# Last tile of a four-block graph network: second half by quarters, then block by block, with epsilon inside the root

### What does this kernel compute?

```python
h = relu(layernorm(x)); x = x + attention(h)             # 16 heads, edges as a mask
h = relu(layernorm(x)); x = x + gcn(h)                   # 1024 -> 1500 -> 1024
h = relu(layernorm(x)); x = x + sage(h)                  # two layers: h @ W_self + mean @ W_neigh + b
h = relu(layernorm(x)); x = x + (h @ W.T + bias)         # W: 1024 x 1024, filled by scatter-add
# layernorm(x) = (x - mean(x)) / sqrt(var(x) + 1e-5), over the 1024 features
```

### What was edited?

Epsilon becomes the bias of the root on ScalarE, and the VectorE addition after the aggregation goes, in all four norms. The shift (minus mean times reciprocal) is made only for tiles that ScalarE normalises; VectorE's tiles use (x - mean) * reciprocal. For the last tile: what the first four steps of W_self left for its second half is added to x early; the last four steps run as two quarters of 256 columns into banks 2 and 3; statistics are taken by four quarters; the 384 columns are normalised as 128 and 256, and transposed, rectified, split and multiplied in blocks of 128. The add of tile 1's output, which stood ahead of the last split, now stands behind it.

```diff
-        LAST_TURN, LAST_OUT = (6, 0, 2), (7, 1, 3)
+        LAST_TURN, LAST_OUT, END_TURN = (6, 0), (7, 1, 3), (2, 6, 0)
+        END_SELF = (2, 3)
...
+            eng.memset(eps[:, :], EPS).then_inc(eps_up, 1)
...
-                wait_normed(eng, 3, t)
+                wait_normed(eng, 3, t if t < NT - 1 else NT)
...
                 eng.wait_ge(var_up, n + 1)
-                eng.activation(rstd[:, t:t + 1], mv[:, t, 1:2], ACT.Sqrt).then_inc(std_up, 1)
+                eng.activation(rstd[:, t:t + 1], mv[:, t, 1:2], ACT.Sqrt, bias=eps[:, 0:1]).then_inc(std_up, 1)
...
-                eng.wait_ge(t_up, 2 * KT + t + 1)
-                eng.activation(a_t[0][:, 0:NT, t * P:(t + 1) * P], last_turn(t), ACT.Relu).then_inc(t_hi, 1)
+                if t < NT - 1:
+                    eng.wait_ge(t_up, 2 * KT + t + 1)
+                    eng.activation(a_t[0][:, 0:NT, t * P:(t + 1) * P], last_turn(t), ACT.Relu).then_inc(t_hi, 1)
+            for k in range(NT):
+                eng.wait_ge(t_up, 2 * KT + NT + k)
+                eng.activation(a_t[0][:, k, (NT - 1) * P:NT * P], ps[:, END_TURN[k], 0:P], ACT.Relu).then_inc(t_hi, 1)
...
             def variance(t, seen, parts=HALF):
                 eng.wait_ge(stats_up, seen)
-                link(eng.bn_aggr(mv[:, t, :], stats[:, t, 0:parts, :].rearrange("p a b -> p (a b)")))
-                eng.tensor_scalar(mv[:, t, 1:2], mv[:, t, 1:2], EPS, None, ALU.add).then_inc(var_up, 1)
+                eng.bn_aggr(mv[:, t, :], stats[:, t, 0:parts, :].rearrange("p a b -> p (a b)")).then_inc(var_up, 1)
 
             def coefs(n, t, by=None):
 
                 eng.wait_ge(std_up, n * NT + t + 1)
                 r = rstd[:, t:t + 1]
-                link(eng.reciprocal(r, r))
+                last = eng.reciprocal(r, r)
                 if by is not None:
-                    link(eng.tensor_tensor(r, r, by[:, t:t + 1], ALU.mult))
-                eng.tensor_scalar(nshift[:, t:t + 1], mv[:, t, 0:1], r, -1.0, ALU.mult, ALU.mult).then_inc(coef_up, 1)
+                    link(last)
+                    last = eng.tensor_tensor(r, r, by[:, t:t + 1], ALU.mult)
+                if t < NORM_ACT[n]:
+                    link(last)
+                    last = eng.tensor_scalar(nshift[:, t:t + 1], mv[:, t, 0:1], r, -1.0, ALU.mult, ALU.mult)
+                last.then_inc(coef_up, 1)
 
             def norm_tile(n, t, by=None):
 
                 coefs(n, t, by)
                 eng.wait_ge(coef_up, n * NT + t + 1)
-                eng.tensor_scalar(normed(n, t), x_cols(n, t), rstd[:, t:t + 1], nshift[:, t:t + 1],
-                                  ALU.mult, ALU.add).then_inc(normed_dve, 1)
+                eng.tensor_scalar(normed(n, t), x_cols(n, t), mv[:, t, 0:1], rstd[:, t:t + 1],
+                                  ALU.subtract, ALU.mult).then_inc(normed_dve, 1)
...
+            def add_quarters(t):
+                for half in range(HALF):
+                    for q in range(HALF):
+                        b = t * HALF + half + half * q
+                        if half or not q:
+                            eng.wait_ge(s_up, b + 1)
+                            c = slice(half * BANK + half * q * PAIR, (BANK if not half else BANK + (q + 1) * PAIR))
+                            bank = END_SELF[q] if half else 2 * t
+                            eng.tensor_tensor(x_sb[:, t, c], ps[:, bank, 0:c.stop - c.start], x_sb[:, t, c],
+                                              ALU.add).then_inc(s_added, 1)
+                            eng.wait_ge(s_added, b + 1)
+                        part_stats(t, half * HALF + q, PAIR)
+                    if not half:
+                        last_lo(t - 1)
+                variance(t, NT * (2 * HALF + PAIRS) + t * HALF + PAIRS, PAIRS)
+
+            def end_lo_(k):
+                eng.wait_ge(t_hi, 2 * KT + NT + k)
+                cols = slice((NT - 1) * P, NT * P)
+                eng.scalar_tensor_tensor(a_t[1][:, k, cols], ps[:, END_TURN[k], 0:P], 0.0, as32(a_t[0][:, k, cols]),
+                                         ALU.max, ALU.subtract).then_inc(t_lo, 1)
...
             add_self(0, 0)
+            eng.wait_ge(w_used, U_S1 + RESIDENT)
+            link(eng.tensor_tensor(x_sb[:, NT - 1, BANK:F], ps[:, NT * HALF - 1, :], x_sb[:, NT - 1, BANK:F], ALU.add))
             add_self(0, 1)
             coefs(3, 0)
             add_self(1, 0)
             add_self(1, 1)
             coefs(3, 1)
             last_lo(0)
-            add_self(2, 0)
-            last_lo(1)
-            add_self(2, 1)
+            add_quarters(2)
             coefs(3, 2)
             eng.wait_ge(coef_up, 3 * NT + 3)
-            eng.tensor_scalar(tmp_n[:, 2, 0:N], x_sb[:, 2, 0:N], rstd[:, 2:3], nshift[:, 2:3], ALU.mult,
-                              ALU.add).then_inc(normed_dve, 1)
+            for c in (slice(0, P), slice(P, N)):
+                eng.tensor_scalar(tmp_n[:, 2, c], x_sb[:, 2, c], mv[:, 2, 0:1], rstd[:, 2:3], ALU.subtract,
+                                  ALU.mult).then_inc(normed_dve, 1)
             last_add(0)
+            for k in range(NT):
+                end_lo_(k)
             last_add(1)
-            last_lo(2)
             last_add(2)
...
+            def self_quarters(t, half):
+                for q in range(2):
+                    c = half * BANK + q * PAIR
+                    eng.wait_ge(s_added, HALF * (t - 1) + q + 1)
+                    for k in range(RESIDENT, KT):
+                        u = U_S1 + k
+                        eng.wait_ge(w_lo, u + 1)
+                        mm = mm3(ps[:, END_SELF[q], 0:PAIR], [a[:, k, t * P:(t + 1) * P] for a in k2],
+                                 [b[:, u % SLOTS, c:c + PAIR] for b in (ring_hi, ring_lo)], k == RESIDENT, k == KT - 1)
+                    mm.then_inc(s_up, 1)
...
+            def turn_end():
+                eng.wait_ge(s_added, HALF * NT + 1)
+                for k in range(NT):
+                    wait_normed(eng, 3, NT - 1 + (k > 0))
+                    eng.transpose(ps[:, END_TURN[k], 0:P], tmp_n[:, NT - 1, k * P:(k + 1) * P],
+                                  ident[:, :]).then_inc(t_up, 1)
+
+            def end_layer(t):
+                cols = slice(t * P, (t + 1) * P)
+                acc = ps[:, LAST_OUT[t], 0:N]
+                for k in range(NT):
+                    eng.wait_ge(t_hi, 2 * KT + t + k + 1)
+                    eng.matmul(acc, a_t[0][:, k, cols], b_t[0][:, k, :], start=k == 0, stop=False)
+                    eng.matmul(acc, a_t[0][:, k, cols], b_t[1][:, k, :], start=False, stop=False)
+                for k in range(NT):
+                    eng.wait_ge(t_lo, 2 * KT + t + k + 1)
+                    mm = eng.matmul(acc, a_t[1][:, k, cols], b_t[0][:, k, :], start=False, stop=k == NT - 1)
+                mm.then_inc(f_up, 1)
...
             turn_last(0)
             self_block(2, 0)
             turn_last(1)
-            self_block(2, 1)
+            self_quarters(2, 1)
             last_layer(0)
             last_layer(1)
-            turn_last(2)
-            last_layer(2)
+            turn_end()
+            end_layer(2)
```

More of the change, by code:

```diff
@@ L105, in gnn_stack @@
         part = sb("part", [P, 1])
+        eps = sb("eps", [P, 1])
         ps = ctx.enter_context(nc.psum_tensor("ps", [P, 8, BANK], F32))
@@ L257, in gnn_stack @@
         stats_up = sem("stats_up")
+        eps_up = sem("eps_up")
         var_up = sem("var_up")
@@ L582, in first_tiles_hi @@
                             eng.wait_ge(var_up, NT + t + 2)
-                            eng.activation(rstd[:, t + 1:t + 2], mv[:, t + 1, 1:2], ACT.Sqrt).then_inc(std_up, 1)
+                            eng.activation(rstd[:, t + 1:t + 2], mv[:, t + 1, 1:2], ACT.Sqrt, bias=eps[:, 0:1]).then_inc(std_up, 1)
             def norms_hi(n, dst):
@@ L595, in turn_hi @@
                     eng.activation(dst[0][:, k:k + 1, :], ps[:, b:b + 1, 0:N], ACT.Relu).then_inc(t_hi, 1)
+            eng.wait_ge(eps_up, 1)
             eng.wait_ge(consts, 1)
@@ L1551, in _ @@
                                  [b[:, u % SLOTS, half * BANK:(half + 1) * BANK] for b in (ring_hi, ring_lo)],
-                                 k == 0, False)
+                                 k == 0, k == RESIDENT - 1 and half * NT + t == HALF * NT - 1)
                 mm.then_inc(w_used, 1)
```

### What did one profiled run look like?

One profiled execution on the slowest core, in us unless ns is written; L12 is line 12 of the kernel. 1 busy time (PEld: TensorE's weight loads), 2 busy tenths in 40 slices (PEclk: granted clock), 3 DMA queues, 4 the chain that ended last, 5 costly groups with the idle time before them and its releaser, 6 DMA issues.

```text
span 619.4 us, 9423 instructions
## 1 busy us (share of the span) xinstructions
PE 586.3 (95%) x3474; PEld 543.1 (88%) x3474; DVE 409.2 (66%) x776; ACT 270.2 (44%) x450; POOL 207.3 (33%) x217
## 2 busy tenths in 40 slices
PE   2799999999999999998999999999989999999996
PEld 1799999999998997776999999888879999888885
DVE  5899997677677677997877754423787333535454
ACT  3433225333345347998325645422365333524211
POOL 4138888866169983667001000000020000000013
PEclk9899999999999999999999999999989999999999
DMA  9996666689993685000546345534151444453002
GB/s 234 395 198 117 117 112 131 131 186 234 244 193 112 115 131 96 1 1 1 97 108 151 89 126 169 171 112 125 59 103 40 130 137 137 133 178 126 6 16 87
DMA packets 107932, 78.24 MB, mean 126 GB/s; under 512 B 46329, under 2 KB 101476, under 8 KB 107504
## 3 DMA queue, kind: packets, MB, share of 16 engines
q1 hardware_dynamic: 95872, 62.21, 37.7%
q0 software_dynamic: 11808, 15.42, 13.5%
q10 hardware_dynamic: 208, 0.03, 0.0%
HBM read 70.68 MB, written 6.96 MB: 125 GB/s over the span
## 4 chain that ended last, share of the span: by engine, by line
PE 79%; DVE 10%; ACT 6%; issue 2%; DMA 1%; POOL 0%; SPq 0%; DVEq 0%; ACTq 0%
PE ps L1226 24%; PE ps L1227 24%; PE ps L1228 24%; DVE b_lo L974 2%; ACT b_hi L670 2%; PE ps L1429 1%; DMA x_sb<-in_x_dram 1%; DVE stats L831 1%; DVE a_lo L871 1%; PE ps L1263 1%; PE ps L1499 1%; DVE x_sb L1140 1%; ACT tmp L663 1%; DVE b_lo L1131 1%; DVE ring_lo L827 1%
## 5 line engine op out<-in xcount | busy, mean ns | idle before, releaser
L1226 PE MATMUL ps<-a_hi,ring_hi 128*128 128x384 f32 (+1 forms) x352 | 119.2, 339 | 0.7 <-ACT idx L619 0.5
L1227 PE MATMUL ps<-a_hi,ring_lo 128*128 128x384 f32 (+1 forms) x352 | 118.4, 336 | 0.0
L1228 PE MATMUL ps<-a_lo,ring_hi 128*128 128x384 f32 (+1 forms) x352 | 118.3, 336 | 0.0
L825 DVE TENSOR_TENSOR ring_lo<-raw,ring_hi 128x1024 fp32r<-128x1024 f32 (+2 forms) x56 | 67.2, 1218 | 54.6 <-ACT ring_hi L544 54.6
L446 POOL DMA_INDIRECT cells<-rows,place x48 | 74.9, 1560 | 32.9 <-DVE rows L933 18.6
L544 ACT ACTIVATE ring_hi<-raw 128x1024 fp32r<-128x1024 f32 (+2 forms) x56 | 57.5, 1047 | 58.5 <-PE ps L1228 58.5
L827 DVE TENSOR_TENSOR ring_lo<-ps,ring_hi 128x1024 fp32r<-128x1024 f32 x56 | 67.4, 1204 | 5.8 <-ACT ring_hi L549 5.7
L818 DVE STREAM_TRANSPOSE ps<-raw 128x1024 f32<-128x1024 f32 x56 | 70.0, 1252 | 0.3
L1226 PEld LDWEIGHTS ps<-a_hi,ring_hi 128*128 128x128 f32 (+1 forms) x352 | 66.3, 188 | 1.3 <-ACT idx L619 0.6
L1228 PEld LDWEIGHTS ps<-a_lo,ring_hi 128*128 128x128 f32 (+1 forms) x352 | 66.4, 189 | 0.1
L1227 PEld LDWEIGHTS ps<-a_hi,ring_lo 128*128 128x128 f32 (+1 forms) x352 | 66.3, 188 | 0.1
(11 more groups left out here) (232 smaller groups left out, 1262.4 us busy)
## 6 DMA issues: line engine op xcount, KB each, us to landing
raw<-in_L_gnn_W_dram SPq DMA_DIRECT2D x22, 512.0 KB, 3.8
raw<-in_L_gnn_W_self_dram SPq DMA_DIRECT2D x16, 512.0 KB, 4.7
raw<-in_L_gnn_W_neigh_dram SPq DMA_DIRECT2D x16, 512.0 KB, 4.6
cells<-d_act POOLq DMA_DIRECT2D x3, 1729.5 KB, 9.5
raw<-in_L_gnn_wq_dram SPq DMA_DIRECT2D x32, 128.0 KB, 6.1
raw<-in_L_gnn_wiq_dram SPq DMA_DIRECT2D x32, 128.0 KB, 4.6
raw<-in_L_gnn_wk_dram SPq DMA_DIRECT2D x32, 128.0 KB, 2.7
raw<-in_L_gnn_wik_dram SPq DMA_DIRECT2D x32, 128.0 KB, 3.1
```

Source lines behind the costliest of these rows:

```text
L825: eng.tensor_tensor(d, r, as32(h), ALU.subtract).then_inc(w_lo, 1)
L1226: eng.matmul(out_, l[0], r[0], start=first, stop=False)
L1227: eng.matmul(out_, l[1], r[0], start=False, stop=False)
L1228: return eng.matmul(out_, l[0], r[1], start=False, stop=last)
```

### How fast was the old version?

| what | before |
|---|---|
| median time | 620.86 us |
| the profiled execution: its time, its span | 621.23 us, 619.4 us |
| TensorE busy, mean granted clock | 586.3 us (95%), 0.993 |
| VectorE / ScalarE / GpSimd busy | 409.2 / 270.2 / 207.3 us |
| one epsilon addition (L836), one shift (L845), 12 of each | 153 ns, 214 ns |
| one pass of a 512-column self product, in the chain at 605.5 to 608.1 | 0.23 us |
| chain that ended last, by engine | TensorE 79%, VectorE 10%, ScalarE 6% |

### What was expected?

The prediction took TensorE to bound the kernel at the end. Blocks 0.9 us plus epsilon and shift 1.3, less 0.12 for the quarters, made about 2.1 us: 618.8 us, range 617.7 to 619.9.

### What happened to the run time?

Run time stayed within half a per cent, down by 0.42%.

The changed kernel takes 618.41 us, the median of 6 runs (617.58 to 619.69), against 621.03 for the kernel before in the same session: a ratio of 0.9958, 95% interval 0.9945 to 0.997, so 1.9 to 3.4 us less. The profiled execution took 619.69 us with a span of 617.8, the longest of the six; its granted clock is 0.989 where three of the others have 0.997.

What follows compares the result with a forecast made beforehand.

Steps and rivals of the forecast that it cites:

- The prediction's step for this: In the norms: epsilon in the root saves 0.15 us from every tile, the shift 0.21 from every third; 1.3 us counted.
- The third norm: Epsilon and the shift lie on the chain in the third normalisation; 0.35 us counted.
- The second norm: Epsilon and the shift lie on the chain in the second normalisation; 0.5 us counted.
- TensorE's wait for tile 1 at the end: In the last normalisation TensorE waits 0.28 us for tile 1; 0.25 us counted from epsilon and the shift.
- what lies on the path comes after: After the last tile's transposes: blocks of 128 end the last product about 1.3 us earlier; 0.9 us counted.
- the 0.9 us counted for the blocks: Last tile's tail: ReLU, subtraction and products overlap in blocks of 128; 0.9 us gain, allowing for queued stores.
- The shorter statistics buy little, the quarters cost 0.12 us: Last tile's second half: TensorE still has tiles 0 and 1's last layer; 24 products take 2.88 us against 2.76.
- The rival, that three stores close together queue: At the end: last store queues, tail's gain is lost, small savings swallowed; 621.0 us, no change; within 0.2% chance 0.12.

### Why the prediction had the right time and half the wrong reason

The prediction was 618.8 us (617.7 to 619.9): 0.9 us from the last tile's tail in blocks, 1.3 us from epsilon in the root and the missing shift, less 0.12 for the quarters. The measured time is 618.41 us, which lies in the range. By the stretches of the traces the blocks gave nothing, the norms 1.9 us instead of 1.3, and the rest of the last tile's change gained 0.16 us where 0.12 was to be lost: 2.06 us where 2.08 was forecast. That the sum fits is luck, as its terms are wrong both ways.

**The main cause of the gain is the shorter string of small operations in the norms.** With epsilon in the root and no shift for VectorE's tiles, and all else as before, the kernel took 0.9978 of the time before (0.9965 to 0.9991), and its trace gives 1.9 us of the 2.0 us that the stretches of the changed kernel's trace add up to (by the timed runs these edits alone are worth 0.6 to 2.2 us and the whole change 1.9 to 3.4, too coarse to fix the share). The prediction's step for this was right, but its sizes were not:

- The third norm gave 0.95 us, not 0.35; from its first add to the first product behind it, all six traces with epsilon in the root take 12.69 or 12.70 us, the two without it 13.64 and 13.65. There VectorE runs the adds, statistics and coefficients of all three tiles as one string, so all three epsilon additions and the one shift add up on it: from its first add to the end of tile 2's normalisation it is 0.80 us shorter (11.84 to 11.04). The rows are VectorE's timeline there, before and after, from tile 1's and tile 2's statistics to tile 2's normalisation.

```profile
449.61 0.21 DVE L835 BATCH_NORM_AGGREGATE mv<-stats 128x2 f32<-128x12 f32 x1
449.85 0.15 DVE L836 TENSOR_SCALAR mv<-mv 128x1 f32<-128x1 f32 x1
449.92 0.74 DVE L1140 SCALAR_TENSOR_TENSOR x_sb<-ps,col_isd,x_sb 128x512 f32<-128x512 f32 x1
...
453.79 0.16 DVE L842 RECIPROCAL rstd<-rstd 128x1 f32<-128x1 f32 x1 [0.27 <-ACT rstd L555]
453.98 0.21 DVE L845 TENSOR_SCALAR nshift<-mv,rstd 128x1 f32<-128x1 f32 x1
454.23 0.81 DVE L851 TENSOR_SCALAR tmp<-x_sb,rstd,nshift 128x1024 f32<-128x1024 f32 x1
```

```profile
449.37 0.21 DVE L844 BATCH_NORM_AGGREGATE mv<-stats 128x2 f32<-128x12 f32 x1
449.49 0.70 DVE L1152 SCALAR_TENSOR_TENSOR x_sb<-ps,col_isd,x_sb 128x512 f32<-128x512 f32 x1
...
453.22 0.17 DVE L850 RECIPROCAL rstd<-rstd 128x1 f32<-128x1 f32 x1 [0.36 <-ACT rstd L559]
453.42 0.81 DVE L863 TENSOR_SCALAR tmp<-x_sb,mv,rstd 128x1024 f32<-128x1024 f32 x1
```

  From the aggregate to the next add it takes 0.31 us before and 0.12 after, so one epsilon addition with its wait holds VectorE for 0.19 us; the shift and its wait cost 0.24 (0.44 from reciprocal to normalisation, now 0.20). Both traces start this string at the same time, at 443.20 and 443.19. The other 0.15 us comes behind it: from the start of that tile's transposes to ScalarE's first ReLU it is 0.51 us before (455.10 to 455.61) and 0.37 after (454.29 to 454.66). TensorE's granted clock from 454 to 456 us, which holds these transposes, was 0.50 before and 1.00 with epsilon alone, the lower and the higher of its two levels (1.2 and 2.4 GHz); what made it fall earlier in the kernel before is open.
- The second norm gave 0.33 us, not 0.5, and the first about 0.2, as forecast (8.10 to 7.95 in the changed kernel's trace, 7.85 with epsilon alone). Whether the first norm's share reaches the end is open: the 309 us behind it vary by 1.4 us from trace to trace.
- TensorE's wait for tile 1 at the end gave 0.1 us, not 0.25. Where ScalarE's root is waited for, part of the gain is paid back: with a bias from a tile the root takes 0.29 us, with none 0.20.

```profile
603.55 0.20 ACT L795 ACTIVATE rstd<-mv 128x1 f32<-128x1 f32 x1 [1.07 <-DVE mv L836]
```

```profile
602.39 0.29 ACT L800 ACTIVATE rstd<-mv,eps 128x1 f32<-128x1 f32 x1 [0.88 <-DVE mv L844]
```

  The Trainium skill, page ScalarE: Activation LUTs, section What ACT_TABLE_LOAD costs, says that a bias or scale given by a pointer to one value for each partition adds about 93 ns; the two rows agree, with 0.09 us.
- In the last tile itself, where the prediction counted nothing because TensorE still has the last layer of tiles 0 and 1 to run, epsilon and the shift gave 0.33 us (14.41 to 14.08 from the start of tile 1's transposes for the last layer to the end of the span, a stretch that the 600 us ahead do not blur).

**The step that failed is "what lies on the path comes after".** There the prediction took the end to be TensorE's last products, the last add and the last store. They do come 1.0 us earlier by the blocks, but the end of the program waits longer for GpSimd. GpSimd adds the last bias to tile 2 as soon as that tile is normalised, and its drain at the program's end takes 7.7 us from the start of those two additions, 5.2 us beyond their 2.5 us of work. It was over at 619.1 of 619.4 us before and at 617.7 of 617.8 after. With these additions left out of the changed kernel the end came 2.05 us sooner, measured from tile 1's transposes, with the last store where it was; left out of the kernel before, 1.37 us sooner. With the changed kernel's tail put back into one piece, the last store left 0.99 us later and the end did not move (13.87 us against 13.92). With the additions left out as well, the tail in one piece ended 1.01 us later than in blocks. So the 0.9 us counted for the blocks is 0.

**"The shorter statistics buy little, the quarters cost 0.12 us" failed for the same reason.** It counted on TensorE alone. The normalised tile releases not only TensorE, which indeed has the last layer of tiles 0 and 1 to run, but GpSimd too. With the half in one piece again, the other edits kept, GpSimd started 0.37 us later and the program ended 0.37 us later. Part of this goes to the normalisation in two pieces, 0.67 us instead of 0.48, so against epsilon alone the rest of the last tile's change gains 0.16 us (14.08 to 13.92).

**The rival, that three stores close together queue, did not come about.** SyncE waits 1.6 us for the last landing in both kernels, and its last landing is over 2.1 us earlier (617.6 and 615.5). The last store left 2.21 us earlier and the span is 1.56 us shorter; the 0.6 us between them are lost because GpSimd's drain ends the program.

### What carries over to other kernels?

Before counting a gain at the end, see which engine finishes last there, its drain included: here the view of the chain ended with VectorE's last add, while the row that set the end was a drain of GpSimd, the engine with the least busy time of the four that compute (207 of 618 us). An operation on a small tile is worth its time and its wait on every engine whose string it stands in, so it is to be counted once for each tile there, less what it costs where it moves. Stretches between two fixed points of a trace showed differences of 0.05 to 0.4 us that medians with 0.8 us on either side could not.

### What did the runs show of the hardware?

GpSimd's drain at the end took 7.73 to 7.77 us in all eight traces, from the start of its last two additions (2.49 to 2.54 us of work together), whether they began at 603 or at 611 us. The Trainium skill, page VectorE: DVE Perf Modes, section The DRAIN you can't avoid, tells of drains of about 12 ns on all engines, from the preamble and postamble around a kernel. The drains here stand at the kernel's own line 50, so they need not be those: SyncE's took 7 ns, ScalarE's 426 to 521 ns, VectorE's 570 to 572 ns, GpSimd's as said. What GpSimd's drain does in the 5.2 us beyond its work was not tried.
